# A cross-attention stage whose operand loads get a copy index as their outermost dimension, and one denominator sum in four left to TensorE

## The chip, the cores and the metric

One core of one Trainium2 chip. The metric is the device time of one execution in microseconds, as the median of several runs. TensorE is called PE here, VectorE DVE, ScalarE ACT, GpSimd POOL, SyncE SP.

## What is computed

The program is a stack of four cross-attention layers and four feed-forward layers on `x` of shape (64, 64, 256), with a second input `ctx` of the same shape. The change touches the last attention layer, and the place where its keys are written down long before. The layer, cut to what matters:

```python
def _L3_xattn_ref(q, k, v, gamma):        # q = layernorm(x), k = v = ctx, each (64, 64, 256)
    N_HEAD = 8
    qh = q.reshape(B, h, dq, Lq)          # h = 8 heads, dq = 8, Lq = 256
    kh = k.reshape(B, h, dq, Lk)          # Lk = 256
    vh = v.reshape(B, h, dv, Lk)
    qk = jnp.einsum('bhdq,bhdl->bhql', qh, kh) * scale
    sm = jax.nn.softmax(qk, axis=-1)
    ret = jnp.einsum('bhql,bhdl->bhdq', sm, vh)
    return gamma * ret.reshape(B, Dv, Lq)
```

The contraction of a head is over only 8 values. Each fp32 operand is split into three bf16 parts (high, middle, low), and all nine products of parts are summed by one bf16 matmul whose contraction has 9 x 8 = 72 rows: row (i, c) of one operand holds part a of value c, row (i, c) of the other holds part m, and all nine pairs (a, m) occur once.

## The kernel before

The kernel is written by hand for each engine: one instruction list per engine, tied by counting semaphores. `x` stays in SBUF as 32 tiles of 128 rows (two batch entries, so 16 heads, a tile).

**Keys.** In the first attention layer (`stage_l0_attention`) POOL splits `ctx` into three bf16 parts, and SP stores them to the DRAM tensor `k_parts` (L307), three stores a tile. This happens some 2,000 us ahead of its use.

**The last attention stage** (`stage_l3_attention`) walks over 32 tiles. SP's list for tile t is, in this order:

- `lay_rows(t+1)` (L2131): waits for `rows_ready`, writes two more rows (the negated row maxima) under the 72 of `q`
- `store(t+4)` (L2109): three stores of the parts of normalized `x` to the DRAM tensor `q_parts`
- `load(t+4)`: waits for `turned_ready` of tile t's last unit, and at its head for the three stores (`q_stored`). It then loads `q` (L2117, one transfer of 72 rows) and `k` (L2120, three transfers of 24 rows), and `vt` (L2124), the values.

```python
q_rows = c.q_parts[:, :, cols, :].rearrange("a c h l -> (a c) (h l)").unsqueeze(1)
sp.dma_start(q[0:R, both, :], q_rows.broadcast_to([3 * DQ3, 3, 2 * H3 * D]))
```

A row of `q` or `k` is 16 heads x 256 bf16 = 8 KB in one piece, in DRAM and in SBUF. The 72 rows of `q` are 24 rows (a, c) with each written three times; each `k` transfer writes the 24 rows (c, m) once. `q` and `k` have four buffers, so the load for tile t+4 goes where tile t was.

PE works a tile in four quads (i = 0 to 3) of four units (r = 0 to 3), a unit being one head pair. In tile t it computes the scores of tile t+2 (`score`, L2259, two matmuls a unit), from which DVE takes the row maxima (L2397). Then it computes the transposed scores of tile t with the maxima in rows 72 and 73 (`score_turned`, L2279), of which ACT takes the exponential (L2363). `read` (L2296, L2302) multiplies the exponentials by the values and by ones; the second gives the softmax denominator. For the denominators POOL first adds the two halves of each exponential (`add_lengths`, L2191, sixteen adds a tile), for every quad i in `SUMMED`, so that `read` needs four matmuls by ones (L2302) a quad and not eight; a quad outside `SUMMED` waits for ACT's exponential instead, and `read` takes both halves.

PE turns the maxima at i = 2 of the tile before; ACT copies them (L2338), which lets `lay_rows` go. POOL also places the values, splits maxima and parts, and adds the result to `x`.

Of the kernel before, what the change touches and what calls it, by code (L numbers as in the profile page):

```python
# [11 lines left out]
BF16 = mybir.dt.bfloat16  # L12
# [5 lines left out]
B, S, D = 64, 64, 256  # L18
# [19 lines left out]
H3 = 8  # L38
DQ3 = S // H3
# [14 lines left out]
def freed(t):  # L54

    return t + 1
# [200 lines left out]
def stage_l0_attention(nc, c):  # L257


    with ExitStack() as ctx:  # L260
# [10 lines left out]
        s = open_sems(nc, ctx, "a_weights a_masks a_pe_pre a_gram a_wk a_mask_chain a_mask_ready a_prob_zero "  # L271
                      "xn_ready feat_ready feat_copied v_ready v_copied keys_ready key_copied rot_ready "
                      "keys_done scores_ready soft_ready prob_ready probT_ready probT_copied read_ready x_done a_chain "
                      "k_low_ready k_chain pool_passed sp_passed "
                      + " ".join([f"ctx_loaded{j}" for j in range(WIDE)] + [f"k_stored{j}" for j in range(WIDE)]))
# [11 lines left out]
        @block.sync  # L287
        def _(sp):
            for dst, src in ((wh[:, :, :], c.d["wh"].rearrange("h d e -> d h e")),
                             (whT[:, :, :], c.d["whT"].rearrange("h e d -> e h d")),  # L290
                             (wkvcT[:, :], c.d["wkvcT"]), (wkr[:, :], c.d["wkr"]),
                             (wk[:, :, 0:KVC], c.d["wkvc"].rearrange("(k p) n -> p k n", p=P))):
                sp.dma_start(dst, src).then_inc(s["a_weights"], 16)
            for b in range(2):
                src = c.d["mask"].rearrange("(t b) k -> b t k", b=2)[b:b + 1].broadcast_to([64, NT, S // 4])
                sp.dma_start(mask8[64 * b:64 * b + 64, :, :].bitcast(I32), src).then_inc(s["a_masks"], 16)
            with sp.Fori(0, NT // WIDE) as i:
                for j in range(WIDE):
                    t = i * WIDE + j
                    sp.wait_ge(s["x_done"], freed(t))  # L300
                    sp.dma_start(ctx_in[:, j, :], ctx_d[bass.ds(t * P, P), :]).then_inc(s[f"ctx_loaded{j}"], 16)
                for j in range(WIDE):
                    t = i * WIDE + j
                    sp.wait_ge(s["k_low_ready"], t + 1)
                    settle(sp, s["sp_passed"])
                    for a in range(3):
                        sp.dma_start(c.k_parts[:, a, bass.ds(t * 2 * H3, 2 * H3), :].rearrange("c h l -> h c l"),  # L307
                                     k_parts[:, j, a, :]).then_inc(s[f"k_stored{j}"], 16)
            for j in range(WIDE):
                sp.wait_ge(s[f"k_stored{j}"], 48 * (NT // WIDE) + 48)  # L310
# [1703 lines left out]
def stage_l3_attention(nc, c):  # L2014

    with ExitStack() as ctx:
        sb = lambda n, sh, dt=F32: ctx.enter_context(nc.sbuf_tensor(n, sh, dt))
        R = 9 * DQ3
        BUF, LEAD, QU = 4, 2, 4
        NP1, NE, AHEAD = 4, 8, 4  # L2020
        SUMMED = range(QU)
        q = sb("q_3", [R + 2, 2 * BUF, H3 * D], BF16); k = sb("k_3", [R + 2, 2 * BUF, H3 * D], BF16)
        mx = sb("mx_3", [P, BUF, 2, 4 * H3]); mx_high = sb("mx_high_3", [P, 4 * H3], BF16)
        rows = sb("rows_3", [8 * H3, BUF, P], BF16)
# [7 lines left out]
        qk_loaded = [f"qk_loaded{n}" for n in range(BUF)]  # L2032
# [3 lines left out]
        s = open_sems(nc, ctx, "pe_passed pool_passed sp_passed act_passed dve_passed key_ones_set pool_ones_set val_zeroed ones_zeroed ones_set used_ready "  # L2036
                      "gamma_loaded scaled xq_ready high_ready rest_ready mid_ready low_ready "
                      + unit_sems + " " + tile_sems + " " + " ".join(qk_loaded + rows_loaded + vt_loaded + stored))
# [62 lines left out]
        @block.sync  # L2101
        def _(sp):
            def store(a):
                wait(sp, "mid_ready", a.t + 1)
                settle(sp, s["sp_passed"])
                wait(sp, "low_ready", a.t + 1)
                settle(sp, s["sp_passed"])
                for n in range(3):
                    sp.dma_start(c.q_parts[n, :, bass.ds(a.t * 2 * H3, 2 * H3), :].rearrange("c h l -> h c l"),  # L2109
                                 parts[:, a.n % 2, n, :]).then_inc(s[stored[a.n % 2]], 16)  # L2110

            def load(a):
                sp.wait_ge(s[stored[a.n % 2]], 48 * (uses(a) + 1))
                settle(sp, s["sp_passed"])
                cols, both = bass.ds(2 * a.t * H3, 2 * H3), slice(2 * a.n, 2 * a.n + 2)
                q_rows = c.q_parts[:, :, cols, :].rearrange("a c h l -> (a c) (h l)").unsqueeze(1)
                sp.dma_start(q[0:R, both, :], q_rows.broadcast_to([3 * DQ3, 3, 2 * H3 * D])).then_inc(s[qk_loaded[a.n]], 16)  # L2117
                k_rows = c.k_parts[:, :, cols, :].rearrange("c m h l -> (c m) (h l)")
                for m in range(3):
                    sp.dma_start(k[3 * DQ3 * m:3 * DQ3 * (m + 1), both, :], k_rows).then_inc(s[qk_loaded[a.n]], 16)  # L2120
                if a.exists(-BUF):
                    sp.wait_ge(s["val_ready"], tile_ready(a.t) - BUF)
                    settle(sp, s["sp_passed"])
                sp.dma_start(vt[:, a.n, :, :], c.d["ctx_cols"][bass.ds(a.t, 1)].rearrange(  # L2124
                    "a p k n -> p (a k) n")).then_inc(s[vt_loaded[a.n]], 16)

            def lay_rows(a):

                sp.wait_ge(s["rows_ready"], tile_ready(a.t))
                settle(sp, s["sp_passed"])  # L2130
                sp.dma_start(q[R:R + 2, 2 * a.n:2 * a.n + 2, :], rows[:, a.n, :]).then_inc(s[rows_loaded[a.n]], 16)  # L2131

            def tile(a):
                if a.exists(1):
                    lay_rows(a.to(1))
                if a.exists(AHEAD):
                    store(a.to(AHEAD))
                if a.exists(BUF):
                    sp.wait_ge(s["turned_ready"], unit_ready(a.t, 3, 3))
                    settle(sp, s["sp_passed"])  # L2140
                    load(a.to(BUF))

            sp.dma_start(gam[:, :], c.d["gamma3"].broadcast_to([P, 1])).then_inc(s["gamma_loaded"], 16)
            sp.wait_ge(s["key_ones_set"], 1)
            store(At(0, 0))
            store(At(0, 1))
            load(At(0, 0))
            store(At(0, 2))
            load(At(0, 1))
            store(At(0, 3))  # L2150
            sp.wait_ge(s["pool_ones_set"], 1)
            load(At(0, 2))
            load(At(0, 3))
            lay_rows(At(0, 0))
            run(sp, tile)

        @block.gpsimd
        def _(pool):
# [57 lines left out]
            def tile(a):  # L2216
                for i in range(QU):
                    for r in range(4):
                        if i in SUMMED:
                            add_lengths(a, i, r)  # L2220
# [29 lines left out]
        def _(pe):  # L2250
# [33 lines left out]
            def read(a, i):  # L2284


                if i in SUMMED:
                    pe.wait_ge(s["sum_ready"], 4 * (len(SUMMED) * a.t + i + 1) + 16)
                else:
# [492 lines left out]
def build_program(nc, d):  # L2782
    c = Core()
    HELD.clear()
    OPENED.clear()
    c.d = d
    with ExitStack() as ctx:
        sb = lambda n, sh, dt=F32: ctx.enter_context(nc.sbuf_tensor(n, sh, dt))
        c.bank = [ctx.enter_context(nc.psum_tensor(f"bank{k}", [P, 512], F32)) for k in range(8)]
        c.x = sb("x_all", [P, NT, D])  # L2790
        c.bn = sb("bn_all", [P, NT, 6])
        c.mean = sb("mean_all", [P, NT])
        c.rstd = sb("rstd_all", [P, NT])
        c.small = sb("small", [P, 5, NT])
        c.minus_half = sb("minus_half", [P, NT])
        c.const = sb("const_sb", [P, CONST_W])
        part = lambda n: c.const[:, CONSTS[n][0]:CONSTS[n][1]]
        c.ident, c.cos, c.sin, c.before, c.iota = (part(n) for n in ("ident", "cos", "sin", "before", "iota"))
        c.moe = nc.dram_tensor("moe_rows", (NX, D), F32, kind="Internal").ap()
        c.think_rows = nc.dram_tensor("think_rows", (B, D), F32, kind="Internal").ap()  # L2800
        c.xn_rows = nc.dram_tensor("xn_rows", (NX, D), F32, kind="Internal").ap()
        c.q_parts = nc.dram_tensor("q_parts", (3, DQ3, B * H3, D), BF16, kind="Internal").ap()
        c.k_parts = nc.dram_tensor("k_parts", (DQ3, 3, B * H3, D), BF16, kind="Internal").ap()
        c.decay, c.lower = part("decay"), part("lower")
        c.cos_one = part("one")
        stage_first(nc, c)
        layers(nc, c)
        stage_last(nc, c)
# [58 lines left out]
```

## Time and profile before

| what | value |
|---|---|
| median of 3 runs | 3467.55 us (3462.12 to 3470.71) |
| profiled execution, its own time | 3462.12 us |
| its span in the profile | 3460.3 us |
| PE busy | 2510.8 us (73%) |
| DVE busy | 1885.8 us (54%) |
| ACT busy | 1061.9 us (31%) |
| POOL busy | 1035.1 us (30%) |
| mean granted TensorE clock | 0.827 of full speed |

Shares over the whole program say little, since its stages have different limits; the stage of the change lies between 2225 and 2785 us. "DMA share" is the mean busy share of the core's 16 DMA engines, so 1.00 is all sixteen at work; where the packets of one engine overlap it can pass 1.

### The profile page before, as it was taken

The page shows a single profiled execution, that of the slowest core. Times are in us where ns is not written, and L with a number is a line of the kernel's source. Part 1 is how long each engine was busy: PE and PEld are TensorE (multiplying, and loading weights), DVE is VectorE, ACT ScalarE, POOL GpSimd, SP SyncE. Part 2 cuts the span into 40 slices and gives each one's busy share as a digit, 9 for nine tenths or more (in the row PEclk, how much of TensorE's full clock was granted, in tenths as well). Part 3 has the DMA queues.
Part 4 walks back from the last instruction along what each step waited for, and adds up shares of the span by engine and source line. Part 5 has one row for each costly group of instructions (what it writes and reads, how often), then busy time and mean ns, then how long its engine had stood idle before and what let it go on. Part 6 is the DMA issues. An engine that isn't in the chain of part 4 may idle for free. (4 is left out here: it accounts for less than half of the span.)

```text
span 3460.3 us, 60639 instructions
## 1 busy us (share of the span) xinstructions
PE 2510.8 (73%) x18188; PEld 1893.5 (55%) x18188; DVE 1885.8 (54%) x4226; ACT 1061.9 (31%) x2699; POOL 1035.1 (30%) x1382
## 2 busy tenths in 40 slices
PE   4768365527554337777777499689899859999998
PEld 3657364426433226666666366455555546777775
DVE  5543791143614647777777544477777643444343
ACT  2443110002012213333334122156656622222222
POOL 2420003400100114444444222378989900000000
PEclk9779655558766669889999799889989959999999
DMA  3220004310010010000000000134334210000001
GB/s 97 56 96 30 12 2 102 86 56 6 0 37 27 24 58 1 0 0 0 0 0 0 25 0 0 37 92 102 91 89 98 58 56 1 0 0 0 0 0 49
DMA packets 114227, 120.24 MB, mean 35 GB/s; under 512 B 18848, under 2 KB 106512, under 8 KB 109424
## 3 DMA queue, kind: packets, MB, share of 16 engines
q1 hardware_dynamic: 110576, 115.24, 12.3%
q0 software_dynamic: 3584, 4.20, 0.8%
q8 instruction: 31, 0.51, 0.1%
q14 instruction: 36, 0.29, 0.0%
HBM read 91.35 MB, written 27.46 MB: 34 GB/s over the span
## 5 line engine op out<-in xcount | busy, mean ns | idle before, releaser
L2397 DVE TENSOR_REDUCE mx<-bank 128x2 f32<-128x512 f32 x512 | 322.0, 680 | 129.8 <-PE bank L2259 127.4
L2628 PE MATMUL bank<-w,xT 128*128 128x352 f32 x1152 | 387.9, 465 | 0.5 <-ACT xT L2666 0.5
L2191 POOL TENSOR_TENSOR es<-e 128x256 f32<-128x256 f32 x512 | 358.3, 726 | 47.8 <-ACT e L2363 45.0
L2363 ACT ACTIVATE e<-bank 128x512 f32<-128x512 f32 x512 | 269.0, 605 | 155.9 <-PE bank L2279 155.3
L2710 DVE TENSOR_TENSOR sig<-bank,sig 128x176 f32<-128x176 f32 x288 | 98.4, 342 | 329.9 <-ACT sig L2672 329.9
L2628 PEld LDWEIGHTS bank<-w,xT 128*128 128x128 f32 x1152 | 207.6, 191 | 85.8 <-issue 12.2
L2259 PE MATMUL bank<-k,q 72*128 72x256 bf16 x1024 | 209.8, 291 | 27.1 <-DMA k<-k_parts 26.6
L1552 POOL TENSOR_TENSOR q_l<-q_l,rot_l 64x1024 f32<-64x1024 f32 x64 | 150.5, 2352 | 245.8 <-DVE rot_l L1696 245.8
L2672 ACT ACTIVATE sig<-bank 128x176 f32<-128x176 f32 x288 | 91.5, 318 | 409.4 <-PE bank L2628 409.4
L2648 PE MATMUL bank<-w,hT 128*128 128x256 f32 (+1 forms) x832 | 206.7, 383 | 0.2 <-ACT hT L2679 0.2
L2279 PE MATMUL bank<-q,k 74*128 74x256 bf16 x1024 | 200.0, 280 | 5.7 <-DMA q<-rows 3.1
L2296 PE MATMUL bank<-e,val 128*32 128x256 f32 x2048 | 151.7, 418 | 42.9 <-POOL es L2191 39.6
L1571 PE MATMUL bank<-qcT,wq_abs 96*128 96x128 f32 x1024 | 171.0, 345 | 11.2 <-ACT qcT L1621 11.2
L2648 PEld LDWEIGHTS bank<-w,hT 128*128 128x128 f32 (+1 forms) x832 | 152.8, 190 | 44.5 <-issue 10.6
L1571 PEld LDWEIGHTS bank<-qcT,wq_abs 96*128 96x128 f32 x1024 | 164.9, 257 | 19.2 <-ACT qcT L1621 19.2
L1593 PE MATMUL bank<-wvo,rd_l 128*128 128x256 f32 x512 | 119.1, 386 | 37.2 <-ACT rd_l L1651 37.2
L2259 PEld LDWEIGHTS bank<-k,q 72*128 72x128 bf16 x1024 | 92.5, 101 | 96.0 <-issue 59.4
L1694 DVE TENSOR_TENSOR q_l<-bank,const_sb 64x512 f32<-64x512 f32 x128 | 88.9, 694 | 88.2 <-PE bank L1571 86.3
L2711 DVE SCALAR_TENSOR_TENSOR hid<-bank,comb,sig 128x176 f32<-128x176 f32 x288 | 115.4, 401 | 36.6
L1593 PEld LDWEIGHTS bank<-wvo,rd_l 128*128 128x128 f32 x512 | 94.6, 190 | 61.6 <-ACT rd_l L1651 50.1
L1606 PE MATMUL bank<-key_l,q_l 128*64 128x64 f32 x2048 | 75.4, 228 | 63.1 <-POOL q_l L1552 37.7
L2279 PEld LDWEIGHTS bank<-q,k 74*128 74x128 bf16 x1024 | 99.3, 100 | 32.1 <-ACT e L2363 7.7
(405 smaller groups left out, 5285.2 us busy)
## 6 DMA issues: line engine op xcount, KB each, us to landing
q<-q_parts SPq DMA_DIRECT2D x32, 576.0 KB
k<-k_parts SPq DMA_DIRECT2D x96, 192.0 KB
w<-in_e0w SPq DMA_DIRECT2D x64, 128.0 KB, 2.5
k_parts<-k_parts_a SPq DMA_DIRECT2D x96, 64.0 KB, 2.0
q_parts<-parts SPq DMA_DIRECT2D x96, 64.0 KB, 2.0
x_all<-in_x SPq DMA_DIRECT2D x4, 1024.0 KB, 9.5
ctx_in<-in_ctx SPq DMA_DIRECT2D x32, 128.0 KB
moe_rows<-zero_b SPq DMA_DIRECT2D x8, 512.0 KB, 6.2
```

The lines of the kernel that those rows point to most:

```text
L1552: nc.gpsimd.tensor_tensor(q[64:P, j, hs, :], q[64:P, j, hs, :], rot[64:P, j, hs, :], ALU.add).then_inc(s["rope_added"], 1)
L1571: last = nc.tensor.matmul(bank(j, h // 4)[:, (h % 4) * P:(h % 4 + 1) * P], wq[:, h, :], qcT[:, j, :], start=True, stop=True)
L1593: last = nc.tensor.matmul(bank(j, 2)[:, 0:D], rd[:, j, hp, :], wvo[:, hp, :], start=(hp == 0), stop=(hp == HP - 1))
L2191: nc.gpsimd.tensor_tensor(es[:, n, :], e[:, n, 0, :], e[:, n, 1, :], ALU.add).then_inc(s["sum_ready"], 1)
L2259: last = nc.tensor.matmul(scores(r)[:, qt * D:(qt + 1) * D], q[0:R, b, h * D + qt * P:h * D + qt * P + P], k[0:R, b, h * D:(h + 1) * D], s ...
L2279: last = nc.tensor.matmul(scoresT(r)[:, lt * D:(lt + 1) * D], k[:, b, h * D + lt * P:h * D + lt * P + P], q[:, b, h * D:(h + 1) * D], star ...
L2296: nc.tensor.matmul(readout[32 * r:32 * r + 32, 0:D], val[:, a.n % 2, r, i, lt, :], e[:, slot(i, r), lt, :], start=(i == 0 and lt == 0), st ...
L2363: nc.scalar.activation(e[:, slot(i, r), :, :].rearrange("p k n -> p (k n)"), scoresT(r)[:, :], ACT.Exp).then_inc(s["exp_ready"], 1)
L2397: v.tensor_reduce(mx[:, a.n, 0, at:at + 2], scores(r)[:, :].rearrange("p (a n) -> p a n", a=2), AX.X, ALU.max, negate=True).then_inc(s["ma ...
L2628: op = nc.tensor.matmul(gates(e)[:, 0:2 * HID3], xT[:, j, k * P:(k + 1) * P], w13[:, k, e * 2 * HID3:(e + 1) * 2 * HID3], start=(k == 0), ...
L2648: op = nc.tensor.matmul(out((j + dt) % 2), hT[0:w, ck, :], w2[0:w, ck, :], start=(ck == 0), stop=(ck == CH - 1))
L2711: v.scalar_tensor_tensor(out=hid[:, j, e * HID3:(e + 1) * HID3], in0=gates(e)[:, HID3:2 * HID3], scalar=c.comb[:, bass.ds(t * U + e, 1)], ...
```

## The change

Three edits.

1. `k_parts` in DRAM gets the layout of `q_parts`: part first, then value index. The stores (L307) write the same pieces of 512 B to other addresses.
2. The loads for a tile are put another way. `q`: the 24 source rows stand inside, and the three copies are the outermost dimension of the source pattern, with a step of zero. `k`: each of the three transfers takes one part m, eight source rows, and writes them three times, the copies outermost. The pairing of the parts is the mirror of the earlier one, all nine pairs as before. Bytes, rows of 8 KB and number of transfers stay.
3. `SUMMED` goes from all four quads to the first three. POOL makes twelve adds a tile, and `read` of the last quad multiplies both halves of the exponentials by ones.

```diff
@@ stage_l0_attention, SP
-                        sp.dma_start(c.k_parts[:, a, bass.ds(t * 2 * H3, 2 * H3), :].rearrange("c h l -> h c l"),
+                        sp.dma_start(c.k_parts[a, :, bass.ds(t * 2 * H3, 2 * H3), :].rearrange("c h l -> h c l"),
                                      k_parts[:, j, a, :]).then_inc(s[f"k_stored{j}"], 16)
@@ stage_l3_attention
-        SUMMED = range(QU)
+        SUMMED = range(0, QU - 1)
@@ stage_l3_attention, SP, load
-                q_rows = c.q_parts[:, :, cols, :].rearrange("a c h l -> (a c) (h l)").unsqueeze(1)
-                sp.dma_start(q[0:R, both, :], q_rows.broadcast_to([3 * DQ3, 3, 2 * H3 * D])).then_inc(s[qk_loaded[a.n]], 16)
-                k_rows = c.k_parts[:, :, cols, :].rearrange("c m h l -> (c m) (h l)")
+                q_rows = c.q_parts[:, :, cols, :].rearrange("a c h l -> (a c) (h l)").unsqueeze(0)
+                sp.dma_start(q[0:R, both, :], q_rows.broadcast_to([3, 3 * DQ3, 2 * H3 * D])).then_inc(s[qk_loaded[a.n]], 16)
                 for m in range(3):
-                    sp.dma_start(k[3 * DQ3 * m:3 * DQ3 * (m + 1), both, :], k_rows).then_inc(s[qk_loaded[a.n]], 16)
+                    k_rows = c.k_parts[m, :, cols, :].rearrange("c h l -> c (h l)").unsqueeze(0)
+                    sp.dma_start(k[3 * DQ3 * m:3 * DQ3 * (m + 1), both, :],
+                                 k_rows.broadcast_to([3, DQ3, 2 * H3 * D])).then_inc(s[qk_loaded[a.n]], 16)
@@ build_program
-        c.q_parts = nc.dram_tensor("q_parts", (3, DQ3, B * H3, D), BF16, kind="Internal").ap()
-        c.k_parts = nc.dram_tensor("k_parts", (DQ3, 3, B * H3, D), BF16, kind="Internal").ap()
+        c.q_parts, c.k_parts = (nc.dram_tensor(n, (3, DQ3, B * H3, D), BF16, kind="Internal").ap()
+                                for n in ("q_parts", "k_parts"))
```

## Rows read from the trace of the kernel before

**Rows 1.** Busy time by stretch: from, to, length, engines, granted clock, DMA share, GB/s.

```profile
2300.00:2720.00 420.00, 380.88 (x4194) 235.20 (x4190) 316.56 (x494) 254.80 (x546) 378.35 (x626) 0.93 0.41 95
```

**Rows 2.** Groups of instructions, 2225 to 2790 us: busy us, mean ns, idle before.

```profile
L2191 POOL TENSOR_TENSOR es<-e 128x256 f32<-128x256 f32 x512 | 358.3, 726 | 47.8 <-ACT e L2363 45.0
...
L2302 PE MATMUL bank<-es,ones 128*32 128x256 f32 x1024 | 88.8, 419 | 0.0
```

**Rows 3.** PE's waits, 2100 to 3000 us: total us, times, longest.

```profile
PE bank L2296 <- POOL es L2191: 39.6, 32, 2.4
...
PE bank L2259 <- DMA k<-k_parts: 26.6, 2, 26.1
```

**Rows 4.** SP's queue in order of time, the stage's start: start, length, what.

```profile
2233.37 0.99 SPq L2117 DMA_DIRECT2D q<-q_parts  x1
2234.41 1.29 SPq L2120 DMA_DIRECT2D k<-k_parts  x3
...
2241.12 1.85 SPq L2109 DMA_DIRECT2D q_parts<-parts  x3
...
2251.58 0.87 SPq L2117 DMA_DIRECT2D q<-q_parts  x1
...
2285.08 0.91 SPq L2117 DMA_DIRECT2D q<-q_parts  x1
```

**Rows 5.** SP's queue in order of time, a tile in the middle, and the last load.

```profile
2504.85 2.10 SPq L2109 DMA_DIRECT2D q_parts<-parts  x3
2508.63 0.95 SPq L2117 DMA_DIRECT2D q<-q_parts  x1
...
2513.99 0.61 SPq L2131 DMA_DIRECT2D q<-rows  x1
...
2720.38 0.96 SPq L2117 DMA_DIRECT2D q<-q_parts  x1
```

**Rows 6.** DMA issues of the whole program: times, KB each, median us to landing.

```profile
q<-q_parts SPq DMA_DIRECT2D x32, 576.0 KB
k<-k_parts SPq DMA_DIRECT2D x96, 192.0 KB
```

**Rows 7.** Busy time by stretch while operand loads run (stage's start, then one tile).

```profile
2256.00:2258.00 2.00, 2.00 (x10) 0.72 (x8) 2.00 (x5) 0.40 (x1) 0.00 (x0) 0.50 0.79 193
2258.00:2260.00 2.00, 2.00 (x8) 0.39 (x6) 2.00 (x4) 0.00 (x0) 0.00 (x0) 0.50 0.75 193
...
2514.00:2515.00 1.00, 1.00 (x11) 0.87 (x9) 1.00 (x2) 0.93 (x2) 0.95 (x4) 1.00 0.78 164
```

**Rows 8.** Busy time by stretch while `wo_l` (128 rows of 16 KB) and smaller weights load.

```profile
1252.00:1254.00 2.00, 0.00 (x0) 0.00 (x0) 0.00 (x0) 0.00 (x0) 0.00 (x0) 0.50 0.97 355
...
1260.00:1262.00 2.00, 0.00 (x0) 0.00 (x0) 0.00 (x0) 0.00 (x0) 0.00 (x0) 0.50 0.98 418
```

**Rows 9.** The stores and loads of `q_parts`: time to landing, least, median, most.

```profile
DMA to landing us min/median/max: 1.9/2.0/9.4
```

**Rows 10.** Busy time by stretch: a short wait of PE, and the stores' packets.

```profile
2505.00:2506.00 1.00, 0.99 (x10) 0.63 (x7) 1.00 (x2) 1.00 (x3) 1.00 (x3) 1.00 0.00 0
2506.00:2507.00 1.00, 0.33 (x4) 0.20 (x8) 1.00 (x3) 0.85 (x2) 1.00 (x2) 0.81 0.30 82
2507.00:2508.00 1.00, 1.00 (x16) 0.44 (x12) 0.14 (x1) 0.00 (x0) 1.00 (x3) 0.50 0.42 115
...
2509.00:2510.00 1.00, 1.00 (x11) 0.43 (x4) 0.00 (x0) 0.00 (x0) 0.83 (x2) 0.50 0.00 0
2510.00:2511.00 1.00, 1.00 (x11) 0.89 (x9) 0.96 (x2) 0.59 (x2) 0.00 (x0) 0.99 0.60 90
```

**Rows 11.** PE in order of time, at low clock (2265 us) and at the stage's end.

```profile
2265.34 0.61 PE L2279 MATMUL bank<-q,k 74*128 74x256 bf16 x2 [1.43 <-DMA q<-rows]
2265.74 0.63 PE L2259 MATMUL bank<-k,q 72*128 72x256 bf16 x2
2266.16 0.63 PE L2279 MATMUL bank<-q,k 74*128 74x256 bf16 x2
...
2769.16 1.07 PE L2296 MATMUL bank<-e,val 128*32 128x256 f32 x16
...
2773.08 1.93 PE L2296 MATMUL bank<-e,val 128*32 128x256 f32 x16 [2.41 <-POOL es L2191]
2774.78 1.08 PE L2302 MATMUL bank<-es,ones 128*32 128x256 f32 x8
```

## The prediction

> **What bounds the kernel now.** I first cut out the stage of the change, then read its engines, its waits, SP's queue and the DMA columns. From 2300 to 2720 us PE is busy 380.9 of 420 us and POOL 378.4, DVE, ACT and the DMA engines clearly less [rows 1]: PE and POOL share the bound, each 90%. The waits say how they touch: once a tile PE waits for POOL's last adds, 39.6 us in all; for the operand loads it waits only at the stage's start, 26.1 us [rows 3]. The rhythm is SP's: the first load of the loop is issued at 2285.08 [rows 4], the last at 2720.38 [rows 5], 27 tiles later, so 16.12 us a tile. The reader should keep three figures: a tile lasts 16.1 us, its load is hidden today, and PE and POOL have one tenth of idle time.
>
> **How the loads run now.** A tile's load is 576 + 3 x 192 = 1152 KB [rows 6], 144 rows of 8 KB. While only such loads run the DMA share stands at 0.75 to 0.79 and does not rise, with 164 to 193 GB/s [rows 7]; while a weight with 128 rows loads it stands at 0.97 to 0.98, with 355 to 418 GB/s [rows 8]. 0.75 of sixteen engines is twelve. Twelve divides 24, the outermost count of the source in both loads (and 72 and 24, those of the targets); sixteen does not. The transfer with 128 rows has all sixteen. So I read the share as the number of engines over which the outermost dimension is dealt, in equal parts.
>
> **Edit 2, the loads.** Afterwards the outermost dimension of all four source patterns has three entries, and three is the only such number that also divides 72 and 24. I take it that each transfer then runs on three engines. This is an inference from two counts (24 and 128) to a third, and the first rival is that it fails. The Trainium skill states the same, in DMA: Bandwidth & Descriptors, Why a DMA increments its semaphore by 16 and not by 1: the count of engines is the largest number up to sixteen that divides the slowest dimension of both patterns, and they are the lowest-numbered. By that page's rule the twelve of the trace are right too, and it speaks against this change.
>
> The four transfers of a tile take the same engines, not other ones in turn: three `k` loads follow one another, and with other twelve each time all sixteen would be busy, which 0.78 [rows 7] excludes. So each of three engines moves 144 / 3 = 48 rows, 393 KB, where an engine has 12 rows today. What a row takes on such an engine is the unknown. Lower bound: in its best two us the `wo_l` load moves 418 GB/s at a share of 0.98, 26.7 GB/s for an engine [rows 8], so 393 / 26.7 = 14.7 us. Upper bound: today's loads, 193 GB/s over twelve, 16.1 GB/s for an engine [rows 7], so 24.4 us. Are 16.1 GB/s the engine's limit for rows of 8 KB, or that of something the twelve share? `wo_l` has longer rows still and the engines go faster, so the row isn't it; the operand loads write 24 or 72 partitions with twelve engines, `wo_l` 128 with sixteen, so I believe that the target is what is shared. Three engines that each write partitions of their own should run like those of `wo_l`. Its first two us give 355 / 0.97 / 16 = 22.9 GB/s, its best 26.7; between them 24, so L = 16.4 us. The Trainium skill, SBUF — State Buffer, Door 1: The DMA port swizzle, gives the sharing a place: groups of four partitions share a port, and 24 partitions reach six ports. At that page's 436 GB/s over 16 ports six give 163, where the trace has 164 in a `k` load; by the page three engines would be free of it, L would be 14.5 us, and the sum below come to about +83 us; by the rate of today's rows it would be +404.
>
> Is L hidden? Cover there seems to be: the load for t+4 is issued at the end of tile t, and its first reader is tile t+2's start. But SP's transfers follow each other on an engine. The start shows it: the stores issued at 2241.12 behind two loads let the load at 2251.58 go only then [rows 4], and a store that lands in 2.0 us otherwise has taken up to 9.4 [rows 9]. So behind load(t+4), on the same three engines, come `vt`, `lay_rows(t+2)` and `store(t+5)`; and load(t+5) is not issued before the last has landed. `lay_rows(t+2)` and with it `store(t+5)` are issued in the middle of tile t+1, some 8 us after load(t+4), well within L. The loads thus form a chain of their own, with this period:
>
> - the 48 rows, 16.4 us
> - `vt` and the maxima's rows on these engines, estimated at 0.4 each, from their small size beside the stores, 0.8 us
> - the stores' packets: share 0.30 and 0.42 over one us each, so 0.7 us [rows 10]
> - from their last byte (by 2508.0 [rows 10]) to the issue at 2508.63 [rows 5], 0.6 us
> - from that issue to the first bytes, at 2510.0 [rows 5, 10], 1.4 us
>
> Together 19.9 us, against 16.12. PE's own tile is below that, 380.9 / 26 tiles = 14.6 us of busy time; so it waits about 4 us a tile, and clock lost in such a wait is paid out of it. After a wait under 1 us the granted clock was 0.50 for 3 us [rows 10].
>
> - Steady part: 27 x (19.9 - 16.12) = +102 us.
> - Start: the rows of the maxima for tile 0 stand behind all four first loads. Today the first transposed scores start at 2265.34, on those rows [rows 11]; afterwards 2234.6 (the first bytes after the issue at 2233.37 [rows 4]) + 4 x 16.4 + 4.6 for the stores, `vt`, rows and their landing = 2304.8: +39 us.
> - End: from the last load's issue to the last transposed scores today 2769.0 - 2720.4 = 49 us, four tiles of 12.2 [rows 5, 11]. Afterwards the rows for tile 29 or 30 stand behind that load: 1.4 + 16.4 + 0.8 and three tiles, 55 us: +6.
>
> SP issues as many instructions as before, in the same order; nothing is moved past another.
>
> **Edit 3, the sums.** POOL loses 128 of 512 adds of 0.726 us, 93 us [rows 2]. PE gains a second set of ones products in one quad of four: L2302 has 1024 records in 88.8 us, so 256 more, +22 us [rows 2]. Alone this would be worth 22 us less at most 39.6 us of waits [rows 3], near -17; if the other engines bound the tile anyway, +22. Under a load chain of 19.9 us both lie in PE's and POOL's new idle time, and I cost them at nothing; if that cover is gone, they count in full.
>
> **Edit 1, the layout.** The same 96 stores of 64 KB in the first layer, the same pieces of 512 B, only other addresses. Their landing isn't waited for within 2,000 us by the loads; POOL waits for it only four tiles later. Cost 0.
>
> **The sum.** +102 +39 +6 = +147 us. The profiled execution took 3462.1 us (span 3460.3), so 3609; the median shown lies 5.4 above it, and with it 3615 us.
>
> **The rivals.**
>
> 1. *The loads stay spread* (ends on the other side). Then only edit 3 acts: 3467 - 17 = 3450 us, between 3428 (all of the wait gained and PE's work hidden) and 3490. For it: the inference rests on two counts, and 0.75 could be the target's limit. Against: the 0.75 to 0.79 holds in `q` and `k` loads alike though the GB/s differ, 193 and 164. It decides from four engines up: L + 3.5 is under 16.1 when 144 rows at 0.34 us each (24 GB/s) are shared by more than 3.9.
> 2. *Three engines, each no faster than today's.* L = 24.4, period 27.9: 27 x 11.8 = 318, start 71, end 15: +404, 3872 us. For it: the rows of 8 KB are the same. Against: `wo_l`.
> 3. *Confined, but hidden in the steady part.* If the stores don't queue behind the load, the cover of a tile is enough: only start and end, +45, 3513 us. Against: the 9.4 us store.
> 4. *PE becomes the bound through its clock.* With a gap each tile the clock may stay at the low level. There a pair of matmuls takes 0.43 us and not 0.22 [rows 11], 32 pairs 13.6 us, and four reads of 3.0 us (1.93 + 1.08, overlapping little [rows 11]) with the added ones product 13: 26.7 us a tile, +286, and with start and end 3832 us. Against: a gap of 1 us cost the clock only 3 us, and the granted clock is 0.93 over the loop.
>
> **How the numbers follow.** Forecast 0.68, rivals 0.09, 0.10, 0.05 and 0.08. The forecast's own range, from L = 14.7 (period 18.2: +56 +33 +5) to 17.5 us with a us more of gaps, is 3560 to 3680. The range of 3505 to 3840 takes in rival 3 and most of rival 4 and leaves out 1 and 2. 0.3%, or 10 us, is what a measurement tells from no change: faster 0.07 and same 0.02 are rival 1, slower the rest.
>
> **What would show it.** In the loop: SP's `q` loads 19 to 21 us apart; a DMA share near 3/16 = 0.19 for most of it, at 60 to 80 GB/s; landing of the stores' near 10 us and not 2.0; a wait of PE on `rows` or `k` in nearly every tile, 3 to 5 us long. At the start the first transposed scores near 2305. POOL busy in the stage down by 93 us. Wrong it would be if the share in a load stays at 0.75, or if it is 0.19 with the loads 28 us apart (rival 2), or with PE busy all the time at a clock of 0.5 (rival 4).

## The result and the profile after

The changed kernel takes 3621.76 us (median of 4 runs, 3618.38 to 3629.47) against 3464.84 us for the kernel before in the same comparison: a ratio of 1.0456, 95% interval 1.0431 to 1.048, so 4.6% slower. The forecast was 3615. The profiled execution has a span of 3621.8 us; its cross-attention stage begins some 8 us later than in the profile of before, and so does that of a kernel in which only the stage itself differs (edit 3 alone, below), so edit 1 isn't needed to explain those 8 us.

Busy time by stretch over the loop of the changed kernel (columns as in the rows of before: length, PE, PEld, DVE, ACT, POOL, granted clock, DMA share, GB/s). It answers to [rows 1]:

```profile
2330.00:2860.00 530.00, 435.78 (x4376) 256.28 (x4365) 316.58 (x491) 260.13 (x542) 307.07 (x519) 0.83 0.21 75
```

PE and POOL are now busy 82% and 58%, and no engine is busier than PE: the stage waits. The DMA share has halved from 0.41 to 0.21. Averaged, it says that the DMA engines are idle; looked at in single microseconds it says something else. The same view, microseconds in and after a load:

```profile
2502.00:2503.00 1.00, 1.00 (x17) 0.59 (x19) 1.00 (x3) 1.00 (x3) 0.81 (x2) 1.00 0.18 74
...
2505.00:2506.00 1.00, 0.00 (x0) 0.00 (x0) 0.00 (x0) 0.00 (x0) 0.00 (x0) 1.00 0.18 74
...
2508.00:2509.00 1.00, 1.00 (x7) 0.70 (x5) 0.28 (x1) 0.60 (x1) 0.00 (x0) 0.50 0.00 1
...
2511.00:2512.00 1.00, 1.00 (x12) 0.40 (x8) 0.19 (x1) 0.45 (x1) 1.00 (x3) 0.50 0.12 49
```

While a load runs, the share stands at 0.18, three of sixteen engines, and they move 74 GB/s, 24.7 each, where the loads of before had 0.75 to 0.79 and 164 to 193 GB/s [rows 7]. At 2505 no compute engine does anything. Here the granted clock is still 1.00 in the gap and falls to 0.50 after it; in a longer gap below it falls inside.

PE's waits (total us, times, longest) from 2225 to 3000 us, answering to [rows 3]:

```profile
PE bank L2260 <- DMA k<-k_parts: 131.8, 31, 34.6
PE bank L2280 <- DMA q<-rows: 28.0, 27, 15.7
```

There is a wait for the load in nearly every tile and the one for POOL's sums is gone. Groups of instructions in the stage (busy us, mean ns, idle before), answering to [rows 2]:

```profile
L2192 POOL TENSOR_TENSOR es<-e 128x256 f32<-128x256 f32 x384 | 269.9, 726 | 279.2 <-ACT e L2364 277.2
...
L2303 PE MATMUL bank<-es,ones 128*32 128x256 f32 x768 | 59.9, 380 | 0.0
...
L2303 PE MATMUL bank<-e,ones 128*32 128x256 f32 x512 | 51.6, 543 | 0.0
```

POOL's adds are down by 88 us; PE's products by ones are up from 88.8 to 111.5.

SP's queue, two tiles in the middle and the last load (start, length), answering to [rows 5]:

```profile
2504.82 2.15 SPq L2109 DMA_DIRECT2D q_parts<-parts  x3
2508.52 0.83 SPq L2117 DMA_DIRECT2D q<-q_parts  x1
...
2518.54 0.63 SPq L2132 DMA_DIRECT2D q<-rows  x1
2525.51 2.16 SPq L2109 DMA_DIRECT2D q_parts<-parts  x3
2529.36 0.85 SPq L2117 DMA_DIRECT2D q<-q_parts  x1
...
2545.19 2.14 SPq L2109 DMA_DIRECT2D q_parts<-parts  x3
...
2876.27 0.82 SPq L2117 DMA_DIRECT2D q<-q_parts  x1
```

The first load of the loop goes at 2326.68 and the last at 2876.27, 27 tiles later: 20.36 us a tile, against 16.12. PE in order of time over the same stretch shows where the load is awaited (in brackets the idle time before, and what ended it), and ACT the instruction that the stores wait for:

```profile
2506.82 0.39 PE L2260 MATMUL bank<-k,q 72*128 72x256 bf16 x2 [2.87 <-DMA k<-k_parts]
...
2526.48 0.39 PE L2260 MATMUL bank<-k,q 72*128 72x256 bf16 x2 [1.84 <-DMA k<-k_parts]
2527.37 0.39 PE L2280 MATMUL bank<-q,k 74*128 74x256 bf16 x2 [0.50 <-DMA q<-rows]
```

```profile
2503.78 0.40 ACT L2353 COPY parts<-rest 128x256 bf16<-128x256 bf16 x1 [0.40 <-POOL rest L2202]
2518.19 0.26 ACT L2339 CAST rows<-bank 64x128 bf16<-64x128 f32 x1 [0.44 <-PE bank L2271]
2524.47 0.40 ACT L2353 COPY parts<-rest 128x256 bf16<-128x256 bf16 x1 [0.40 <-POOL rest L2202]
```

Read as a loop: the middle part is ready at the end of a tile (2504.2), the stores go at 2504.82, the load behind them at 2508.52, PE has it at 2526.48 (it is the load for the scores of the tile after next), and the tile that begins there ends with its own stores at 2545.19. From stores to stores that is 40.4 us for two tiles, 20.2 each. This round trip isn't the chain that the prediction had in mind.

The stage's loss in the three terms of the sum, in us, each taken from SP's and PE's times as in the prediction:

| | forecast | measured |
|---|---|---|
| loop, 27 tiles | 102 (19.9 a tile) | 114 (20.36 a tile) |
| start, first load's issue to first transposed scores | 39 | 34 (66.2 against 32.0) |
| end, last load's issue to last transposed scores | 6 | 9 (57.2 against 48.6) |
| sum | 147 | 157 |

### The profile page after: what moved, and what is told of

The parts are those of the page before. It is cut to its first block and busy times, and to the rows that moved or that the text cites. A ratio compares the mean times of both kernels' runs of the same rounds, so it can differ in the third digit from the quotient of the medians.

```text
span 3621.8 us, 60793 instructions
## 1 busy us (share of the span) xinstructions
PE 2573.6 (71%) x18426; PEld 1923.9 (53%) x18444; DVE 1889.0 (52%) x4226; ACT 1069.2 (30%) x2699; POOL 948.7 (26%) x1254
## 5 line engine op out<-in xcount | busy, mean ns | idle before, releaser
L2192 POOL TENSOR_TENSOR es<-e 128x256 f32<-128x256 f32 x384 | 269.9, 726 | 279.2 <-ACT e L2364 277.2
L2260 PE MATMUL bank<-k,q 72*128 72x256 bf16 x1024 | 224.5, 308 | 131.8 <-DMA k<-k_parts 131.8
L2280 PE MATMUL bank<-q,k 74*128 74x256 bf16 x1024 | 217.0, 299 | 30.6 <-DMA q<-rows 28.0
L2297 PE MATMUL bank<-e,val 128*32 128x256 f32 x2048 | 162.1, 441 | 4.2 <-ACT nd L2359 3.4
```

Source lines behind the costliest of these rows:

```text
L2192: nc.gpsimd.tensor_tensor(es[:, n, :], e[:, n, 0, :], e[:, n, 1, :], ALU.add).then_inc(s["sum_ready"], 1)
L2260: last = nc.tensor.matmul(scores(r)[:, qt * D:(qt + 1) * D], q[0:R, b, h * D + qt * P:h * D + qt * P + P], k[0:R, b, h * D:(h + 1) * D], s ...
L2280: last = nc.tensor.matmul(scoresT(r)[:, lt * D:(lt + 1) * D], k[:, b, h * D + lt * P:h * D + lt * P + P], q[:, b, h * D:(h + 1) * D], star ...
L2297: nc.tensor.matmul(readout[32 * r:32 * r + 32, 0:D], val[:, a.n % 2, r, i, lt, :], e[:, slot(i, r), lt, :], start=(i == 0 and lt == 0), st ...
```

## The experiments

Ratios are to the kernel before, measured beside each on the same chip, with 95% intervals. In the diffs the semaphores' increments and the counts that PE waits for are left out.

**Edit 3 alone.** The kernel before with

```diff
-        SUMMED = range(QU)
+        SUMMED = range(0, QU - 1)
```

> The kernel before with edit 3 alone: three quads of four summed on GpSimd, the loads as before. The prediction's cost for it alone: 22 us more TensorE work less at most 39.6 us of waits, near -17 us, so about 3450 us (3428 to 3490). The rival that the other engines bound a tile anyway gives +22. The DMA share inside a load stays at 0.75 to 0.79.

Measured: 3429.07 us, ratio 0.9898 (0.9877 to 0.9919): about 35 us faster, twice the forecast gain. Busy time by stretch and the added group:

```profile
2300.00:2680.00 380.00, 366.56 (x4423) 234.60 (x4415) 317.46 (x497) 257.69 (x551) 310.51 (x526) 1.00 0.45 106
```

```profile
L2302 PE MATMUL bank<-es,ones 128*32 128x256 f32 x768 | 60.2, 382 | 0.0
L2302 PE MATMUL bank<-e,ones 128*32 128x256 f32 x512 | 34.4, 387 | 0.0
```

A tile takes 14.55 us (loads at 2296.56 and 2689.49). PE is busy 96% of the time, and its granted clock is 1.00 throughout where it was 0.93 over the loop [rows 1]: with the waits for POOL, the short stretches at low clock after them [rows 10] have gone too. In the loop the gain is 42 us (27 times 16.12 less 14.55), more than the 39.6 us of waits: PE's busy time a tile fell from 14.6 to 14.0 us though it makes more products. The products by ones cost only 6 us more (94.6 against 88.8) at that clock.

**Edits 1 and 2 alone.** The changed kernel with `SUMMED = range(QU)`.

> The changed kernel with all four quads summed on GpSimd again: edits 1 and 2 alone. The prediction says that edit 3 lies in new idle time, so this should take what the changed kernel takes, 3622 us within 10. If edit 3 counted in full under the new loads, it would differ from it by 17 us or more. The whole loss is then that of the loads: about +155 us against before.

Measured: 3629.80 us, ratio 1.048 (1.0454 to 1.0506). That is 2.4 thousandths, some 8 us, above the changed kernel, with intervals that overlap. The loads make the whole loss, and they bury the 35 us that edit 3 is worth by itself.

**No broadcast dimension.** The changed kernel with the same layout and rows in the same places, `q` as three transfers and `k` as nine:

```diff
-                sp.dma_start(q[0:R, both, :], q_rows.broadcast_to([3, 3 * DQ3, 2 * H3 * D]))
+                for m in range(3):
+                    sp.dma_start(q[3 * DQ3 * m:3 * DQ3 * (m + 1), both, :], q_rows)
...
-                    sp.dma_start(k[3 * DQ3 * m:3 * DQ3 * (m + 1), both, :],
-                                 k_rows.broadcast_to([3, DQ3, 2 * H3 * D]))
+                    for n in range(3):
+                        at = 3 * DQ3 * m + DQ3 * n
+                        sp.dma_start(k[at:at + DQ3, both, :], k_rows)
```

> The changed kernel, same layout in DRAM, same rows in the same places, but no broadcast dimension: q in three transfers of 24 rows, k in nine of 8 rows. If the outermost count decides how many engines a transfer gets, the DMA share is 0.75 in the q part and 0.50 in the k part of a load, and the time is that of edit 3 alone (near 3450 us), the load hidden again. If the new layout or the order in which rows are read were the cause, it stays near 3620 us with a share near 0.19.

Measured: 3475.69 us, ratio 1.0041 (1.0024 to 1.0058). Most of the loss is gone, so neither the layout nor the order of reading made it. But it is 47 us above edit 3 alone, which wasn't expected. The profile is of an execution of 3485.07 us, within the runs' 3470.75 to 3492.70. The DMA columns show where the load is slow; a microsecond of the `q` part and one of the `k` part:

```profile
2503.00:2504.00 1.00, 1.00 (x21) 0.47 (x13) 0.60 (x1) 0.79 (x2) 1.00 (x2) 1.00 0.80 213
...
2509.00:2510.00 1.00, 1.00 (x19) 0.55 (x20) 1.00 (x3) 1.00 (x3) 0.83 (x2) 1.00 0.48 82
```

0.80 and 0.48 are twelve and eight engines, as the outermost counts 24 and 8 say. But the eight move 82 GB/s, 10 for an engine, where three move 74 in the changed kernel. Eight engines that write eight neighbouring partitions are hardly faster than three that write apart. SP has issued all nine `k` transfers by 2505.7, so it isn't the issue that holds them. The load issued at 2501.24 reaches PE at 2513.40, and PE waits for loads 65.7 us in 18 waits, 29.6 of them at the stage's start. Loads at 2501.24 and 2535.03, with one between, make it 16.9 us a tile here.

**Only `q` on three engines.** The changed kernel with `k` as in the last diff.

> The changed kernel with q as it is there (three copies outermost) and k in nine plain transfers of 8 rows. The three lowest engines then move 24 + 9 = 33 rows and not 48, 11.3 us at 24 GB/s. Theory of the queue (the prediction's chain: the stores queue behind the load): period 11.3 + 3.5 = 14.8 us, hidden; only the start is longer, about +17 us over edit 3 alone. Theory of the round trip (the stores leave at a tile's end, the load follows them, and the tile after next waits for it, so two tiles last one tile of TensorE, about 15, plus 4.5 us to the load's issue plus 13.3 us to its landing): 32.7 us for two tiles, 16.4 each, so about +45 us over edit 3 alone.

Measured: 3560.27 us, ratio 1.0272 (1.0247 to 1.0298), 131 us over edit 3 alone. The two theories in the expectation are the prediction's queue (stores behind the load) and the round trip read above; both are far too low. The number they share was wrong: the load isn't 11.3 us long, since the nine small transfers drag as above; from the load's issue at 2508.21 to PE's start on it at 2524.27 are 16.1 us. With that, and a tile of 17 us for 15, the round trip gives some 38 us for two tiles; 18.65 us a tile was measured. As a test between the two it fails, since two things were changed at once. PE in order of time, and a microsecond of its wait, in which the granted clock is down to 0.50 while PE still stands:

```profile
2524.27 0.61 PE L2261 MATMUL bank<-k,q 72*128 72x256 bf16 x2 [6.58 <-DMA k<-k_parts]
```

```profile
2521.00:2522.00 1.00, 0.00 (x0) 0.00 (x0) 0.00 (x0) 0.00 (x0) 0.00 (x0) 0.50 0.35 119
```

**Only `k` on three engines.** The changed kernel with the `q` part of the diff alone: no transfer writes fewer than 24 partitions.

> The changed kernel with q in three plain transfers of 24 rows (twelve engines) and k as it is there (three copies outermost, three engines). The three engines move 6 + 24 = 30 rows, 10.0 us at 24.7 GB/s, and no transfer writes fewer than 24 partitions. Theory of the queue: period 10.0 + 3.5 = 13.5 us, below TensorE's own tile: hidden, near the 3429 us of edit 3 alone plus some 15 us at the start, 3445. Theory of the round trip: tile of TensorE 15 us + 4.5 to the load's issue + 12 to its use = 31.5 us for two tiles, 15.8 each against 14.6: 3445 + 27 x 1.2 = about 3480 us.

Measured: 3511.32 us, ratio 1.0128 (1.0109 to 1.0147). The queue theory had 3445, the round trip 3480. The load moves over three engines for only part of its time, and it isn't hidden even so. PE's waits in the middle, and a microsecond between the end of the load's bytes and the next load:

```profile
2498.12 0.61 PE L2261 MATMUL bank<-k,q 72*128 72x256 bf16 x2 [3.32 <-DMA k<-k_parts]
2532.48 0.61 PE L2261 MATMUL bank<-k,q 72*128 72x256 bf16 x2 [3.42 <-DMA k<-k_parts]
```

```profile
2513.00:2514.00 1.00, 1.00 (x14) 0.62 (x16) 1.00 (x2) 1.00 (x4) 0.80 (x2) 1.00 0.00 0
```

One wait in two tiles, 34.36 us apart: this is the round trip, seen bare. Its parts are 17.1 us for a tile (not 15, since the granted clock is 0.50 from 2498 to 2504, after the wait), 4.5 to the load's issue and 12.8 to its use. The loop's rate is (17.1 + 4.5 + 12.8) / 2 = 17.2 us, and 17.17 was measured over 27 tiles. The chain of load behind load would have allowed 13.5, and it can't be what holds the rate: from 2513 to 2517 the DMA engines stand.

**Earlier stores.** The changed kernel with the parts of `q` made two quads earlier:

```diff
-                        if (i, r) == (3, 0) and a.exists(AHEAD):      # POOL: rest_and_low
+                        if (i, r) == (1, 0) and a.exists(AHEAD):
...
-                        if (i, r) == (2, 3) and a.exists(AHEAD):      # ACT: high
+                        if (i, r) == (1, 1) and a.exists(AHEAD):
                             high(a.to(AHEAD))
-                    if i == 3 and a.exists(AHEAD):
-                        mid(a.to(AHEAD))
+                        if (i, r) == (2, 0) and a.exists(AHEAD):
+                            mid(a.to(AHEAD))
...
-                        if (i, r) == (1, 2) and a.exists(AHEAD):      # DVE: norm
+                        if (i, r) == (0, 0) and a.exists(AHEAD):
```

> The changed kernel with the parts of q made two quads earlier in a tile (norm, high, rest_and_low and mid moved forward), so that the stores go out in the middle of a tile and not at its end. Theory of the round trip (tile's end, stores 0.7 us later, load 3.7 us after them, landing 18 us on, then the tile after next; two tiles in 40.4 us): the stores' 3.7 us and most of the step before leave the loop, about 36 us for two tiles, 18 each, and 3622 - 27 x 2.2 = about 3560 us. Theory of the queue (the prediction's chain): the stores now really queue behind the load before and land with its end; the period stays 19.9 and the time within 10 us of 3615, with landings of the stores near 10 us and not 2.2.

Measured: 3605.39 us, ratio 1.0394 (1.0379 to 1.041), 0.6% below the changed kernel. A tile takes 19.72 us (loads at 2321.20 and 2853.58). SP's queue of this kernel:

```profile
2507.95 0.63 SPq L2132 DMA_DIRECT2D q<-rows  x1
2509.36 2.16 SPq L2109 DMA_DIRECT2D q_parts<-parts  x3
2518.95 0.84 SPq L2117 DMA_DIRECT2D q<-q_parts  x1
2519.91 2.40 SPq L2120 DMA_DIRECT2D k<-k_parts  x3
```

The stores go at 2509.36, in the middle of a tile, yet the load follows only at 2518.95. SP's waits for the stores from 2300 to 2860 us, of this kernel and of the changed one:

```profile
SPq L77 <- DMA q_parts<-parts: 134.1, 27, 6.0
```

```profile
SPq L77 <- DMA q_parts<-parts: 51.9, 27, 6.2
```

5.0 us a tile against 1.9. The stores are behind the load before, on the three engines that they share, and the next load goes only with its end. The sign that was expected for this, landings near 10 us, is not there: the profile gives the stores a median of 2.7 us and 8.0 at most over the loop; SP's wait is what shows it. So the chain that the prediction described exists, with a period of 19.7 us for its 19.9; it stands 0.6 us below the round trip, and stops the gain that the round trip alone would have given (3560).

**A busy PE ahead of the wait.** Twenty matmuls whose result is overwritten, before the wait for the load (`fill` is true in the tile loop):

```diff
+                pe.wait_ge(s["max_ready"], unit_ready(a.t, i, r) - NP1)
                 if i == 0 and r == 0:
+                    for _ in range(20 if fill else 0):
+                        nc.tensor.matmul(scores(r)[:, 0:D], q[0:R, 2 * ((a.n + 2) % BUF), 0:P],
+                                         k[0:R, 2 * ((a.n + 2) % BUF), 0:D], start=True, stop=True)
                     pe.wait_ge(s[qk_loaded[a.n]], 64 * a.g + 64)
-                pe.wait_ge(s["max_ready"], unit_ready(a.t, i, r) - NP1)
```

> The changed kernel with 20 matmuls of 256 columns (about 2.1 us at full clock) whose result is overwritten, put on TensorE ahead of its wait for a tile's load, so that the engine is busy in most of the gap. Theory of the round trip: a tile's own TensorE time is in the loop of two tiles, so if the granted clock no longer falls after the gap (7 us at 0.50 a tile, some 3 us lost) the two tiles take about 2.8 us less, 27 x 1.4 = 38 us, near 3584 us. Theory of the queue: TensorE's time is idle cover; 3622 us unchanged. If the clock falls all the same, unchanged under both, or up to 20 us slower.

Measured: 3619.24 us, ratio 1.0435 (1.0419 to 1.0451): no change that counts. But its condition wasn't met. In every other tile the fill covered the wait and the clock stayed at 1.00; in the tiles between, a wait of 3.7 us was left behind the 2.4 us of fill and the clock fell as before:

```profile
2522.53 2.36 PE L2256 MATMUL bank<-k,q 72*128 72x256 bf16 x20
2524.72 0.38 PE L2263 MATMUL bank<-k,q 72*128 72x256 bf16 x2
...
2539.09 2.36 PE L2256 MATMUL bank<-k,q 72*128 72x256 bf16 x20
2545.15 0.61 PE L2263 MATMUL bank<-k,q 72*128 72x256 bf16 x2 [3.70 <-DMA k<-k_parts]
```

What a tile at full clock throughout would be worth is open.

**Both together.** The last two diffs.

> Both together. Round trip alone: 36 - 2.8 = 33 us for two tiles, 16.6 each, about 3525 us. If a chain of load behind load with 19.9 us stands right below it: no faster than the early stores alone, about 3615 us.

Measured: 3601.65 us, ratio 1.0382 (1.0366 to 1.0398), the same as the earlier stores alone, though the granted clock over the loop is now 0.91 for 0.85 (2325 to 2860 us). PE's time is cover once the queue sets the pace.

**A version that beats both.** The loads of the kernel before, three quads summed, and the earlier stores.

> Edit 3 alone (loads as before, twelve engines) with the same earlier parts and stores: a candidate to beat 3429 us. TensorE waits 7 us for loads after the stage's start and 5.6 us for the rows of the maxima; the loads go 3.7 us earlier, so at most 13 us and some clock come back: 3415 to 3430 us. If its loop is set by TensorE alone: no change.

Measured: 3415.73 us, ratio 0.9841 (0.9824 to 0.9858), against 0.9898 without the earlier stores: intervals apart. After the stage's first wait, PE's waits there for loads and for rows come to 1.4 us in all.

```profile
2300.00:2680.00 380.00, 373.86 (x4556) 243.21 (x4555) 325.10 (x511) 262.14 (x565) 316.70 (x538) 1.00 0.46 108
```

PE is busy 98% at full clock, 14.12 us a tile.

**Two quads summed.** The same with `SUMMED = range(0, QU - 2)`.

> Loads as before, early stores, and only two quads of four summed on GpSimd. TensorE gets another 22 us of ones products at the prediction's price and has no wait for GpSimd left to lose, so it should be 15 to 25 us slower than with three quads (3416 us): about 3435 us. If GpSimd still held TensorE back at three quads, it would be faster.

Measured: 3425.27 us, ratio 0.988 (0.9861 to 0.99): slower than three quads by some 13 us, by the ratios. PE is the bound at three already.

## Why the prediction came out, and where it was wrong

**Three engines.** Right: the share while a load runs is 0.18, and the counts 3, 8, 12 and 16 have all been seen, each with the outermost count that the inference from 24 and 128 said. The kernel without the broadcast dimension excludes the layout as the main cause: with the same layout 146 of the 157 us are gone. With the rule of the Trainium skill (DMA: Bandwidth & Descriptors, Why a DMA increments its semaphore by 16 and not by 1), the largest count up to sixteen that divides both, the traces agree: shares of 0.18, 0.48, 0.75 to 0.80 and 0.97 to 0.98.

**The speed of an engine.** Right: 24 GB/s forecast between 16.1 and 26.7, 24.7 measured, so 15.9 us for the 48 rows. Rows of 8 KB don't hold an engine at 16.1 GB/s, then; something that the twelve share does. That it is what they write to is argued, not shown. The eight engines at 82 GB/s on eight partitions fit it, but they also read eight source rows where the twelve read 24, and no run parts the two ends. The Trainium skill (SBUF — State Buffer, Door 1: The DMA port swizzle) puts it in ports that groups of four partitions share; no run here isolates them.

**The chain and its place.** Wrong. The prediction said that `store(t+5)` is issued "in the middle of tile t+1, some 8 us after load(t+4)", queues behind the load, and that this sets the period. The order on SP had been read, but only for `lay_rows`: that one does go 10.0 us after the load (2518.54). The stores wait for the middle part, which ACT copies in the last quad, and go 17.0 us after it (2525.51), when the load is nearly through. What sets the period is the round trip over two tiles, a tile's end to the stores, the load and the tile after next, 20.2 us of the 20.36 measured. The landings of the stores near 10 us, forecast as a sign, are missing: the median is 2.2 (over the whole program).

```profile
DMA to landing us min/median/max: 2.0/2.2/17.7
```

That the number came out all the same is luck: the chain described is real and only 0.6 us shorter, as the earlier stores bring out. For a load of other length it would have failed: with `k` alone on the three engines, 30 rows there and not 48, the described chain says hidden, and the kernel is 1.3% slower.

**PE's clock as idle cover.** Wrong in the same way. In a round trip a tile's own PE time counts, 17 us with the low stretch after each gap. In the kernel with `k` alone on three engines that shows as 17.1 where 15 had been expected. Rival 4, a clock low all the time, didn't come: 0.83 over the loop.

**Edit 3 at nothing.** Borne out under the new loads: 8 us, with intervals that overlap. Its own worth was mis-sized: -17 us said, -35 measured. The mis-sized term was the added work, 22 us at the price of before and 6 measured. That price held stretches at low clock, which went with the waits: 419 ns a product before, 382 and 387 now, which is part of the difference.

**Edit 1.** Nothing seen: the first layer's last store is issued at 219.4 us, with 218.7 before.

**The rivals.** Loads still spread: excluded by the share. Three engines at today's speed: excluded by 24.7. Confined but hidden: excluded by the waits. The 3832 us of rival 4 isn't what its terms give as written: 3467 and 286, 39 and 6 are 3798.

## What to carry to other kernels

Read the outermost count of both patterns of a transfer before anything else: in every kernel here it decided how many DMA engines worked, and a low mean DMA share can be three engines that hardly rest. Then don't stop at one chain. Ask for every transfer which instruction its wait hangs on and when in the tile that one runs, and write down the round trips over two or more tiles too; two loops of nearly the same length hide each other until one is shortened.

## What the hardware showed that wasn't expected

- An engine's own rate fell where many of them wrote few neighbouring partitions: twelve on 24 partitions moved 164 GB/s (13.7 an engine), eight on 8 partitions 82, three on partitions of their own 74 (24.7 an engine). The number of source rows differs between them too.
- A PE wait of 2.87 us was followed by about seven at half clock, from 2507.5 to 2514.5, that began only after the engine had resumed. It isn't the resuming that brings it: in the wait of 6.58 us with only `q` on three engines the clock was at 0.50 by 2521, three us before PE went on. Where a fill left no gap, the clock held. Removing 39.6 us of short waits on POOL brought 35 us although it added work, with a granted clock of 1.00 for 0.93.
